# Taking attention maxima twelve tiles ahead instead of fourteen, and storing them after all position transfers

**Trace summary.** The page is one execution under the profiler, slowest core; times in us unless marked ns, Lnnn a source line. Parts: engine busy times, 40 slices in busy tenths (PEclk is TensorE's granted clock), DMA queues, the critical chain, the costliest instruction groups (busy, mean ns, idle before and its releaser), DMA issues. The chain is left out here.

```text
span 852.4 us, 31595 instructions
## 1 busy us (share of the span) xinstructions
PE 769.3 (90%) x11590; PEld 465.6 (55%) x11590; DVE 717.3 (84%) x1020; ACT 621.6 (73%) x1167; POOL 309.0 (36%) x456
## 2 busy tenths in 40 slices
PE   3999939999999999999999999999989419999994
PEld 1668912444444444444444444444449406999994
DVE  5975867999999999999999999999917996888883
ACT  3676614988888888888888888888884425766662
POOL 5640000013343343402223243341112753677762
PEclk9999957999999999999999999999999758999998
DMA  6255983455554555444555546544105533555550
GB/s 182 75 141 143 373 280 100 101 131 140 145 141 122 141 141 142 129 113 111 151 140 142 138 139 164 147 125 108 39 19 206 166 106 86 123 133 128 134 112 14
DMA packets 90042, 114.48 MB, mean 134 GB/s; under 512 B 40347, under 2 KB 57017, under 8 KB 88450
## 3 DMA queue, kind: packets, MB, share of 16 engines
q1 hardware_dynamic: 79248, 80.35, 35.4%
q0 software_dynamic: 9424, 26.44, 11.6%
q10 hardware_dynamic: 1314, 6.96, 2.2%
HBM read 77.38 MB, written 33.19 MB: 130 GB/s over the span
## 5 line engine op out<-in xcount | busy, mean ns | idle before, releaser
L928 DVE TENSOR_REDUCE neg_max<-max_ps 128x1 f16<-128x1024 f32 x384 | 452.3, 1221 | 32.4 <-PE max_ps L769 24.8
L911 ACT ACTIVATE probs<-ring_ps 128x512 f32<-128x512 f32 x768 | 413.2, 596 | 62.6 <-PE ring_ps L803 52.2
L803 PE MATMUL ring_ps<-q_side,k_side 113*32 113x512 f16 x3072 | 239.0, 383 | 4.4 <-ACT probs L911 1.6
L815 PE MATMUL out_ps<-probs,values 128*32 128x256 f32 x3072 | 199.4, 379 | 0.2 <-ACT probs L911 0.2
L769 PE MATMUL max_ps<-k_side,q_side 48*128 48x256 f16 x1536 | 136.4, 278 | 15.2 <-ACT ident L886 9.2
L660 POOL COPY max_copies<-neg_max 128x32 f16<-128x32 f16 x48 | 10.1, 211 | 335.0 <-DVE neg_max L928 335.0
L815 PEld LDWEIGHTS out_ps<-probs,values 128*32 128x32 f32 x3072 | 92.3, 110 | 70.0 <-ACT probs L911 0.7
L803 PEld LDWEIGHTS ring_ps<-q_side,k_side 113*32 113x32 f16 x3072 | 73.5, 94 | 86.5 <-ACT probs L911 33.4
L769 PEld LDWEIGHTS max_ps<-k_side,q_side 48*128 48x128 f16 x1536 | 47.9, 95 | 120.8 <-issue 77.3
L1444 PE MATMUL hid_ps<-slot_t,w_top 128*118 128x128 f16 x312 | 68.5, 219 | 0.2 <-ACT slot_t L1499 0.2
L1448 PE MATMUL hid_ps<-slot_t,w_tail 128*118 128x128 f16 x312 | 68.3, 219 | 0.0
(11 more groups left out here) (236 smaller groups left out, 1299.9 us busy)
## 6 DMA issues: line engine op xcount, KB each, us to landing
q_side<-rel_split SPq DMA_DIRECT2D x384, 64.0 KB, 2.5
q_side<-qk_split SPq DMA_DIRECT2D x192, 64.0 KB, 2.5
rel_split<-expert_weights ACTq DMA_DIRECT2D x6, 1024.0 KB, 4.9
rel_split<-expert_weights SPq DMA_DIRECT2D x6, 1024.0 KB, 6.0
q_side<-qk_split SPq DMA_DIRECT2D x48, 128.0 KB, 2.8
k_side<-qk_split SPq DMA_DIRECT2D x144, 32.0 KB, 1.8
token_rows<-tn_parts SPq DMA_DIRECT2D x8, 512.0 KB, 3.7
expert_weights<-in_w_t POOLq DMA_DIRECT2D x32, 117.2 KB, 3.3
```

The costliest lines, as they stand in the source:

```text
L803: last = nc.tensor.matmul(ring_ps[turn_of(k) % BANKS][at:at + COLS, :], k_side[slot(s)][:, tile * P + at:tile * P + at + COLS], queries, s ...
L815: last = nc.tensor.matmul(out_ps[quarter * 2 * HD:(quarter + 1) * 2 * HD, :], values[j][:, tile, :], probs[:, u % 2 * GROUP + 2 * i + quar ...
L911: nc.scalar.activation(probs[:, u % 2 * GROUP + i, :], ring_ps[turn_of(k) % BANKS][:], ACT.Exp).then_inc(exp_done, 1)
L928: nc.vector.tensor_reduce(neg_max[:, j % 2, t:t + 1], max_ps[t % 2][:], AX, ALU.max, negate=True).then_inc(tile_max, 1)
```

**Old kernel.**

| what | before |
|---|---|
| median of 3 runs | 857.27 us (855.27 to 857.72) |
| profiled execution | 854.17 us, span 852.4 us |
| busy over the span | TensorE 769.3, VectorE 717.3, ScalarE 621.6, GpSimd 309.0 us |
| between 230 and 590 us of the span | TensorE 357.25, VectorE 339.02, ScalarE 316.84 of 360 us |
| TensorE clock granted there | 1.00 |
| maxima (L928) over the span | 384 reductions, mean 1221 ns |
| exponentials (L911) over the span | 768, mean 596 ns |
| normalization, once per head | reciprocal (L938) 0.20 us, product (L943) 0.29 us |

**Task.**

```python
qkv = xf @ qkv_w.T + qkv_b                       # 48 (image, head) pairs of 1024 tokens
rel_h = jnp.einsum('bhwc,hkc->bhwk', r_q, Rh)
rel_w = jnp.einsum('bhwc,wkc->bhwk', r_q, Rw)
bias = (rel_h[:, :, :, :, None] + rel_w[:, :, :, None, :]).reshape(b * heads, n, n)
attn = jax.nn.softmax(jnp.einsum('bnd,bmd->bnm', q * scale, k) + bias, axis=-1)
out = jnp.einsum('bnm,bmd->bnd', attn, v)
```

**Change tried.** The raw scores and maxima of a later head are started with the third pair of tiles of a step instead of with the second, so that four tiles, not six, are done before a step begins that computes the other four, not two. The transpose of the maxima and ScalarE's copy of them move from the second pair to the third (`MAX_AT` 8 to 13), and the turned output and its normalization from the third to the second (`TURNED_AT` 13 to 8). The wait for the loads of the head two steps ahead moves to the third pair too. All eight position transfers are issued ahead of the store of maxima, instead of four ahead and four behind.

```diff
-    MAX_AT, TURNED_AT, TURN = 8, 13, 2 * KT + 2
+    MAX_AT, TURNED_AT, TURN = 13, 8, 2 * KT + 2
+    AHEAD = KT // 2
...
-            at = k + (k >= MAX_AT)
-            return at + (at >= TURNED_AT)
+            first, second = sorted((MAX_AT, TURNED_AT))
+            at = k + (k >= first)
+            return at + (at >= second)
...
                     load_products(sp, g, head(s, 3), slot(s, 3))
-                    load_positions(sp, g, head(s, 3), slot(s, 3), (0,))
+                    load_positions(sp, g, head(s, 3), slot(s, 3))
                 if s.after(1):
                     store_max(s.n + 1, slot(s, 1))
-                if s.after(3):
-                    load_positions(sp, g, head(s, 3), slot(s, 3), (1,))
...
-            for n, tiles in ((0, KT), (1, 6)):
+            for n, tiles in ((0, KT), (1, AHEAD)):
...
-                    if u == 1 and s.after(2):
+                    if u == 2 and s.after(2):
                         pe.wait_ge(loaded[slot(s, 2)], 16 * LOADS * (head(s, 2) + 1))
                     for i in range(2):
-                        if u == 0 and s.after(1):
-                            raw_scores(s.n + 1, slot(s, 1), 6 + i, True)
-                        if u >= 1 and s.after(2):
-                            raw_scores(s.n + 2, slot(s, 2), 2 * (u - 1) + i, True)
+                        if u < 2 and s.after(1):
+                            raw_scores(s.n + 1, slot(s, 1), AHEAD + 2 * u + i, True)
+                        if u >= 2 and s.after(2):
+                            raw_scores(s.n + 2, slot(s, 2), 2 * (u - 2) + i, True)
...
-                    if u == 1 and s.after(1):
+                    if u == 1 and s.before(1):
+                        bank_free(s, TURNED_AT)
+                        turn_out(s.n - 1)
+                    if u == 2 and s.after(1):
                         bank_free(s, MAX_AT)
                         transpose_max(s.n + 1, slot(s, 1))
-                    if u == 2 and s.before(1):
-                        bank_free(s, TURNED_AT)
-                        turn_out(s.n - 1)
...
-                        if k + 1 == MAX_AT and s.after(1):
+                        if turn_of(k) + 1 == MAX_AT and s.after(1):
                             copy_max(s.n + 1, slot(s, 1), head(s, -1) + 1 if s.before(1) else None)
...
-                        if u == 0 and s.after(1):
-                            take_max(s.n + 1, slot(s, 1), 6 + i, False)
-                        if u >= 1 and s.after(2):
-                            take_max(s.n + 2, slot(s, 2), 2 * (u - 1) + i, u == 1 and i == 0)
-                    if u == 2 and s.before(1):
+                        if u < 2 and s.after(1):
+                            take_max(s.n + 1, slot(s, 1), AHEAD + 2 * u + i, False)
+                        if u >= 2 and s.after(2):
+                            take_max(s.n + 2, slot(s, 2), 2 * (u - 2) + i, u == 2 and i == 0)
+                    if u == 1 and s.before(1):
                         normalize(s.n - 1, head(s, -1), slot(s, -1), s.before(2))
```

**Effect.** New time over old: 1.019, so slower.

The changed kernel takes 873.81 us (median of 4 runs, 873.41 to 874.39) against 857.5 us (855.27 to 858.27) for the kernel before. The ratio is 1.019, with a 95% interval from 1.0164 to 1.0216. The profiled execution has a span of 872.0 us, 19.6 more than before.

The account below looks back on a forecast made before the run. VectorE paced the 10.33 us head before; the late store of maxima was to stretch it to 10.7 us, 0.35 us more for 46 heads, 16 us in all, giving 873 us, 8 times in 10 between 856 and 892.

Parts of the forecast that it names:

- No work changes, only order and lead: In the attention loop of 48 heads, no instruction is added or removed; only order and lead change.
- 1.9 us of slack turn into 0.65 us of lateness: Store of maxima: landing at 415.8 us before scores at 417.75 us; after four more exponentials, landing at 418.4 us.
- A loop of 10.75 us, 11.2 with the moved stall: Scores to first exponential 0.65 us, twelve exponentials 7.1, copy and issue 0.3, landing 2.6, semaphore 0.1; whole stall gives 11.2.
- about 10.4 us for closely packed exponentials: The attention head's loop from scores over store to next scores would take about 10.4 us with packed exponentials.
- 0.35 us in each of 46 heads: A head of the attention loop was taken at 10.7 us, 0.35 us more for each of 46 heads: 16 us.
- TensorE waits in order, so VectorE starves: In the attention loop, raw scores behind TensorE's waiting scores come late too, leaving VectorE without work; no separate size given.
- Moving the position transfers ahead costs nothing: Sync queue: at 0.5 us apiece, eight position transfers are issued by about 415.1 us, before the store is ready.
- The shorter lead could gain 0.1 us a head: VectorE's work makes about 10.26 us of a 10.33 us head, so at most some 0.1 us could be gained there.

**Why the prediction was right, and which terms of it were off.**

The prediction was 873 us, between 856 and 892; 873.81 us was measured.

**The main cause.** The change puts ScalarE's copy of the turned maxima behind the twelfth exponential of a head in place of the eighth, so the store of maxima leaves about 2.6 us later in a head and its landing falls on the start of the next head's scores, which read it. The score matmuls then wait for the store 17.9 us in all. It is shown by removal: with every transfer and engine instruction of the loop kept, but the scores no longer reading the stored row, the changed kernel took 849.91 us; the same edit took the kernel before only from 856.67 to 854.14 us. It is shown by addition as well: the later turn alone, put into the kernel before (856.98 us), gave 870.45 us, and a store held back by nothing but four more transfers ahead of it in the queue gave 869.8 us.

**"No work changes, only order and lead."** This step said that no instruction is added or removed. Right: the maxima are busy 452.5 us against 452.3. The 17.9 us that the score matmuls now wait for the store are near the whole 19.6 us between the two spans.

**"1.9 us of slack turn into 0.65 us of lateness."** Slack is the time between the landing of the store and the scores that read it; the step expected it to be used up by four more exponentials ahead of the store. The mechanism was right, the size wrong for a single head. The step took the median landing of 2.6 us from the kernel before as the landing in every head. In the change the landing lies between 1.8 and 3.1 us, with a median of 2.2. The Trainium skill, "DMA: Bandwidth & Descriptors", section on the anatomy of one DMA on the GpSimd path, gives a fixed part of about 2.0 us for setup and completion whatever the size. The least landing of this 8 KB store, sent from the sync engine's queue, is 1.8 us and so lies near it, but it isn't constant here: it reaches 4.3 us in the kernel before.

**"A loop of 10.75 us, 11.2 with the moved stall."** The step added up the chain from the first scores of a head over the store to those of the next; the moved stall is one of 0.45 us that ScalarE has in the group in which the output is turned. Its terms, in a head without a wait: scores to first exponential 0.45 us (411.29 to 411.74; 0.65 was assumed), twelve exponentials 7.63 us (411.74 to 419.37; 7.1, or 7.6 with the moved stall, which did come ahead of the copy, at 417.00 us), copy and issue 0.29 us, and then 1.96 us from store to scores (2.7 assumed). The sum is 10.33 us, the period of a head in the kernel before, which VectorE sets: the loop closes with nothing to spare when the store lands in 1.8 us. (The step also named about 10.4 us for closely packed exponentials, without its terms; that is near what such a head shows.) So the cost isn't 0.35 us in each of 46 heads. Some heads lose nothing; between 230 and 590 us 15 waits cost 10.5 us, 0.7 us each; and TensorE lost 7.0 us of work between 120 and 230 us alone. That the forecast of 16 us met the measured 16.3 us is luck in part: overrated typical heads and unforeseen expensive ones made up for each other.

**"TensorE waits in order, so VectorE starves."** Right: a wait of 0.92 us for the store is followed by 1.31 us of idle ScalarE and 1.30 us of idle VectorE, and VectorE was busy 10.6 us less in 360 us. A median of the heads would not show this, since the engine that sets the pace loses each stall for good.

**"Moving the position transfers ahead costs nothing."** True only of a settled head of the change, where the eighth of them is issued at 407.32 and the store waits for its copy until 409.33 us. In three of the first heads the step failed: the position transfers were still being issued when the copy was ready, and held the store by 1.5, 1.1 and 0.3 us; the waits behind these three stores are 6.2 of the 17.9 us, and the holds, 2.9 us together, can account for less than half of them; no run separates the two. It is not true of the move by itself either: in the kernel before, where the copy is ready earlier, it delays the store, and the time was 869.8 us.

**"The shorter lead could gain 0.1 us a head."** This was a gain on VectorE that was set aside as small, and the lead is not what costs. With the store out of the way, the changed kernel's median (849.91 us) is 4.2 us below that of the kernel before with the same edit (854.14 us). The two profiled spans stand the other way (854.2 and 851.0 us), but in them the last score matmul starts at 630.4 and 631.1 us, so the loops are equally long and the difference lies behind them. The period of a head is 10.33 us in the changed kernel too. In the traces the new order gains nothing in the loop; whether the lower median is more than the spread of the runs (848.67 to 856.03 against 851.34 to 856.97 us) stays open.

**What stays open.** Why a landing takes 3 us in one head and 1.8 in the next wasn't isolated. Of the 15 stalled heads between 230 and 590 us of the change, 12 have a GpSimd weight load issued 0.1 to 0.2 us ahead of the store, and every head with such a load stalls. With GpSimd's loads issued ahead of its splits instead, more than 1 us earlier, the kernel still took 873.19 us: the waits there were 10 for 9.5 us where they had been 15 for 10.5, and now fell on the heads with a 384 KB load or with three smaller ones. GpSimd's traffic is not the only thing that goes with a long landing: that of the store at 145.15 us, right behind eight position transfers and with no GpSimd load near it, took 3.2 us. A kernel without GpSimd's traffic wasn't tried. How much of the early loss is due to the position transfers ahead of the store is open too. Turning the maxima two score blocks earlier cut the waits for the store to 9.7 us and yet left 870.6 us; in one early head of that kernel the store left 2.6 us behind its copy, held by four position transfers. That this is the main reason for the missing gain is likely but not shown.

**What to carry to other kernels.**

For every small transfer that feeds the next round, work out its slack: from the end of what produces it, plus the landing, to the first reader. If a reordering uses that slack up, take the spread of landings from the trace, not their median, and expect a loss in the heads where it is long. Two changes that each use the same slack don't simply add up: here they cost 13.5 and 12.8 us alone and 16.3 us together, so undoing only one of them may give little back. Look at the first rounds of the loop too: here the queue held the store by up to 1.5 us there, and not at all later. And a reader's dependence can be taken away while all the work stays, which tells a late transfer from every other effect of a new order.

**What the runs showed of the hardware that was not expected.**

The same 8 KB store landed in 1.8 to 4.3 us in one stretch of the kernel before, with the DMA engines busy half of the time (share 0.52). A stall of 0.9 us on TensorE made 1.3 us of idle VectorE behind it, which waits for the raw scores that stand behind the next score blocks in TensorE's order; that the difference comes from those blocks is likely but was not tested. Issuing the weight loads of GpSimd ahead of its splits did not protect the store; it made fewer and longer stalls (10 of 0.95 us on average in place of 15 of 0.7 us between 230 and 590 us) at nearly the same time (873.19 against 873.81 us).
